# Routing matmuls two product groups later, and the first expert weight split ahead of the gathers

**Trace summary.** The page is one execution under the profiler, slowest core; times in us unless marked ns, Lnnn a source line. Parts: engine busy times, 40 slices in busy tenths (PEclk is TensorE's granted clock), DMA queues, the critical chain, the costliest instruction groups (busy, mean ns, idle before and its releaser), DMA issues.

```text
span 441.6 us, 12194 instructions
## 1 busy us (share of the span) xinstructions
PE 422.3 (96%) x5292; PEld 339.5 (77%) x5292; DVE 240.8 (55%) x464; ACT 155.9 (35%) x228; POOL 200.0 (45%) x192
## 2 busy tenths in 40 slices
PE   4999999999999998999999999999999999999893
PEld 2877888878888887788877877888778888787672
DVE  2775744635446567614346257257064666767376
ACT  4443252433333322425113311313665666830000
POOL 3646047564530346376003343000998777735710
PEclk9999999999999999999999999999999999999997
DMA  7932005020000002040201301104567878724753
GB/s 281 402 136 95 2 1 194 4 96 3 3 3 1 3 4 96 4 156 13 85 0 73 119 1 50 48 1 143 191 244 247 258 256 280 259 102 144 202 163 104
DMA packets 15869, 49.36 MB, mean 112 GB/s; under 512 B 2465, under 2 KB 2881, under 8 KB 13121
## 3 DMA queue, kind: packets, MB, share of 16 engines
q1 hardware_dynamic: 12352, 38.02, 24.3%
q0 software_dynamic: 2880, 9.44, 6.9%
q10 hardware_dynamic: 576, 1.05, 0.7%
HBM read 39.06 MB, written 9.44 MB: 110 GB/s over the span
## 4 chain that ended last, share of the span: by engine, by line
PE 89%; DVE 3%; issue 3%; POOL 3%; DMA 1%; ACT 0%; POOLq 0%; DVEq 0%
PE bank L416 24%; PE bank L418 22%; PE bank L417 22%; PE bank L507 4%; PE bank L533 3%; PE bank L589 2%; PE bank L462 2%; PE bank L605 2%; POOL w_lo L1148 2%; PE bank L576 2%; PE bank L567 2%; PE bank L516 1%; PE bank L753 1%; PE bank L472 1%; PE bank L478 1%
## 5 line engine op out<-in xcount | busy, mean ns | idle before, releaser
L1148 POOL TENSOR_TENSOR w_lo<-w_stage,w_hi 128x512 fp32r<-128x512 f32 x48 | 62.7, 1338 | 16.8 <-ACT w_hi L872 16.8
L416 PE MATMUL bank<-xt_hi,w_hi 128*128 128x512 f32 x160 | 66.7, 417 | 0.5 <-issue 0.5
L418 PE MATMUL bank<-xt_hi,w_lo 128*128 128x512 f32 x160 | 62.7, 392 | 0.0
L417 PE MATMUL bank<-xt_lo,w_hi 128*128 128x512 f32 x160 | 62.4, 390 | 0.0
L1176 POOL TENSOR_TENSOR p_rows<-p_rows,row_inv 128x512 f32<-128x512 f32 x16 | 16.7, 1044 | 76.1 <-DVE row_inv L1429 76.1
L900 ACT ACTIVATE q_t<-bank,bias_col 128x512 f32<-128x512 f32 x24 | 16.5, 687 | 74.6 <-PE bank L418 74.6
L416 PE MATMUL bank<-w_hi,xt_hi 128*128 128x512 f32 x96 | 38.9, 405 | 2.9 <-issue 1.6
L1276 POOL DMA_INDIRECT g_rows<-xn_rows_dram,row_token x20 | 20.6, 1029 | 42.2 <-DVE row_token L1708 33.2
L418 PE MATMUL bank<-w_hi,xt_lo 128*128 128x512 f32 x96 | 37.5, 391 | 0.0
L417 PE MATMUL bank<-w_lo,xt_hi 128*128 128x512 f32 x96 | 37.5, 390 | 0.0
L416 PEld LDWEIGHTS bank<-xt_hi,w_hi 128*128 128x128 f32 x160 | 30.1, 188 | 7.8 <-issue 2.3
(11 more groups left out here) (194 smaller groups left out, 910.2 us busy)
## 6 DMA issues: line engine op xcount, KB each, us to landing
w_stage<-weights_dram SPq DMA_DIRECT2D x9, 1024.0 KB, 5.1
y_rows_dram<-y_rows SPq DMA_DIRECT2D x20, 256.0 KB, 3.6
w_stage<-w_experts_dram SPq DMA_DIRECT2D x4, 1024.0 KB, 5.6
e_stage<-w_experts_dram SPq DMA_DIRECT2D x4, 1024.0 KB, 5.6
c_stage<-ctx_tail_dram SPq DMA_DIRECT2D x3, 1024.0 KB, 5.0
x<-x_in_dram SPq DMA_DIRECT2D x2, 1024.0 KB, 12.4
xn_rows_dram<-xn SPq DMA_DIRECT2D x8, 256.0 KB, 2.0
b_exp<-b_experts_dram SPq DMA_DIRECT2D x8, 256.0 KB, 5.4
```

The lines of the kernel that those rows point to most:

```text
L416: pe.matmul(out, l_hi(c), r_hi(c), start=(c == 0), stop=False)
L417: pe.matmul(out, l_hi(c), r_lo(c), start=False, stop=False)
L418: mm = pe.matmul(out, l_lo(c), r_hi(c), start=False, stop=(c == KC - 1))
L1148: ins = pool.tensor_tensor(w_lo[:, k, c, :], stage[:, c, :], w_hi[:, k, c, :].bitcast(F32), ALU.subtract)
```

**Starting point.**

| what | value |
|---|---|
| median of the runs | 443.93 us |
| profiled execution: time, span | 443.45 us, 441.6 us |
| busy, TensorE / VectorE / ScalarE / GpSimd | 96% / 55% / 35% / 45% |
| TensorE granted clock over the span | 0.994 |
| share of the chain that ended last, TensorE | 89% |
| 20 gathers, issue to landing, min / median / max | 4.1 / 6.7 / 8.1 us |
| key groups ("fk", 0, 3) and ("fk", 1, 0), start of their evacuations by ScalarE | 310.97, 313.69 us (2.72 apart) |
| VectorE's one-hot tiles complete | 305.22 us |
| high part of ("ex", 0) complete on ScalarE | 308.90 us |

**Reference program.**

```python
qkv = (x @ W_qkv + b_qkv).reshape(B, S, 3, H, hd)
q, k, v = (qkv[:, :, 0], qkv[:, :, 1], qkv[:, :, 2])
attn = softmax(jnp.einsum('bqhd,bkhd->bhqk', q, k) / jnp.sqrt(hd))
attn_out = jnp.einsum('bhqk,bkhd->bqhd', attn, v).reshape(B, S, D)
gate = jax.nn.softmax(x @ W_gate + b_gate, axis=-1)
top_g, top_i = jax.lax.top_k(gate, TOP_K)
combine = jnp.sum(jax.nn.one_hot(top_i, E) * top_g[..., None], axis=2)
expert_out = jnp.einsum('bsd,edf->bsef', x, W_experts) + b_experts
moe_out = jnp.einsum('bsef,bse->bsf', expert_out, combine)
return attn_out + moe_out
```

**Modification.** Three moves, with no work added or taken away. On TensorE the two groups ("fk", 0, 3) and ("fk", 1, 0) go ahead of the routing matmuls. On ScalarE the evacuation of ("fk", 1, 2) goes ahead of the high part of ("ex", 1). On GpSimd the low part of ("ex", 0) goes ahead of the wait for the list of tokens and the first four gathers.

```diff
                 features(("fk", 0, 1))
                 features(("fk", 0, 2))
 
+                features(("fk", 0, 3))
+                features(("fk", 1, 0))
                 pe.wait_ge(sem["placed_done"], 2)
                 for t in range(NT):
                     for k in range(2):
                         mm = pe.matmul(bank[7][:, 0:NR], at_low[:, t, k, :], at_high[:, t, k, :],
                                        start=(t == 0 and k == 0), stop=(t == NT - 1 and k == 1))
                 mm.then_inc(sem["place_mm"], 1)
-                features(("fk", 0, 3))
-                features(("fk", 1, 0))
                 features(("fk", 1, 1))
                 features(("fk", 1, 2))
...
             act.wait_ge(sem["place_mm"], 1)
             block_keys(0)
             out_t(("fk", 1, 1), 5, k_t)
+            out_t(("fk", 1, 2), 5, k_t)
             split_w(("ex", 1))
-            out_t(("fk", 1, 2), 5, k_t)
             gathered_hi(0)
...
             for t in range(4, NT):
                 tile_std(2, t)
+            split_w(("ex", 0))
...
             for i in range(4):
                 gather(i)
-            split_w(("ex", 0))
             split_w(("ex", 1))
```

**Predicted.** The prediction took TensorE to bound the stretch and added about 1 us of waiting for the first gathers: 443.9 + 1.1 = 445.0 us, range 443.6 to 446.7.

**After the run.** Change in run time: +1.3%.

The changed kernel takes 449.38 us, the median of four runs (448.13 to 450.16), against 444.01 us for the kernel before (four runs): 1.0127 times, 95% interval 1.0094 to 1.016. On a second chip it took 449.05 against 443.99 us, 1.0123 (1.0069 to 1.0177). The change makes the kernel about 5 us slower, where about 1 us was forecast.

The account below looks back on a forecast made before the run.

Parts of the forecast that it names:

- TensorE bounds the stretch and waits for nothing at the routing matmuls: Routing stage to first expert tile: TensorE's only gap is 0.82 us; routing matmuls start at 306.21 without waiting, no gain.
- the slack of the gathers goes from 5 us to about zero: First gather, issued near 314.7 instead of 309.20, lands near 319.8 if it takes 5.1 us; TensorE wants it at 320.03.
- GpSimd's split ahead of the gathers costs them little or nothing by itself: The 5.07 us split of the first expert weight fills GpSimd's idle time, from about 309 to 314, before the gathers.
- the first gather would land in 6.3 us, 7.7 at most: Beside two 1 MB loads the first gather takes 5.1 to 7.7 us, taken as 6.3; TensorE waits about 1 us.
- TensorE loses only the wait: At the first gathered tiles TensorE waits about 1 us and, being full afterwards, does not win it back.
- the gap of 0.82 us ahead of the first expert matmul: Before 324.71 TensorE waits for the evacuation ending at 324.62, not the split that ended at 319.48; the gap stays.
- the strongest way to the faster side, 443.1 us: The 0.82 us gap is the split after all and gathers land in time; faster by over 0.2% had chance 0.07.
- the other items move inside slack: The change's remaining moved work shifts within slack; no cost was added for it.

**Why the prediction was wrong.**

The prediction said 445.0 us (443.6 to 446.7); the kernel took 449.38. The direction was right, the size was not. Of the 4.4 us between them, about 2.6 is a wait for the first gathers that was put at 1.1 us and measured 3.65, and 1.6 is a fall of TensorE's clock that was not in the sum.

**Main cause.** The first gathers reach TensorE 3.65 us late, and the idle time costs another 1.60 us of lower clock. Together 5.25 us of the 5.4 us lost. What makes the gather that late is the meeting of two moves: the routing matmuls, 5.4 us later, start the second weight's load and the gathers late, and GpSimd's earlier split lets the third weight's load be issued at 316.03 instead of 320.21, beside those gathers. With all three moves kept and that one load held until the gathers had landed, the first gather took 6.5 us instead of 9.1, the wait was 1.09 instead of 3.65, the clock did not fall, and the kernel took 445.99 us (1.0069 times the kernel before, against 1.0127). From the last attention product ahead of the turn to the first expert matmul it then took 7.07 us; the changed kernel takes 11.01 and the kernel before 5.69. So 1.4 us of the loss in this stretch stay with the late routing and one load beside the gathers, and the third weight's load adds 3.9. Each move without the other costs less there: with the routing matmuls put back the wait was 1.54 us (the kernel took 446.06 us), with GpSimd's split put back it was 1.10 us at that place, but with 3.2 us of waits further on (448.11 us).

**That TensorE bounds the stretch and waits for nothing at the routing matmuls: right.** The move could win nothing there, and it won nothing: TensorE has no wait at them before or after.

**That the slack of the gathers goes from 5 us to about zero: right.** The gather was issued at 315.32, forecast 314.7, in an execution that ran 0.69 us later from before 304 us on; TensorE came to the turn at 320.79 against 320.03.

**That GpSimd's split ahead of the gathers costs them little or nothing by itself: right.** The first gather is issued 4.39 us ahead of the last attention product with the split ahead of the gathers, and 4.39 us with the split put back behind them.

**That the first gather would land in 6.3 us, 7.7 at most: wrong, and the step that failed most.** The two loads beside it had been seen, but the gather's time was taken from other gathers of the kernel before. The slowest of those took 8.1 us, more than the 7.7 that bounded the sum, and stood beside one load and smaller transfers. Here two loads of 1 MB were issued within 1.1 us, and the gather took 9.1 us. From 319.3 to 322.3 us the weight queue moved 113 packets (0.90 MB) and the gathers' queue 87 (0.30 MB), on DMA engines that were busy all the time, at 404 GB/s from 318 to 324 us. The Trainium skill, DMA: Bandwidth & Descriptors, section "Issuing engines are not separate DMA queues", says that DMAs issued by different engines run on the same 16 DMA engines and interleave with each other. The trace agrees: between 320.32 and 321.32 us 32 packets of the weight queue and 30 of the gathers' queue moved. The bytes could have been counted: 2.1 MB of weights and 1.05 MB of the four gathers, at 404 GB/s (the kernel before moves 408 between 328 and 330 us), are 7.8 us of full DMA engines. Behind an issue at 314.93 all of it can't have moved before 322.7, and TensorE wants its first tiles at 320.8. This is an estimate from sizes and the measured rate, and it bounds the last gather and not the first; but the first one landed, at 324.4, only when 1.02 of the gathers' 1.05 MB had moved. In the kernel before it landed with 0.52 MB moved; the runs don't say why it came so late among the four here.

**That TensorE loses only the wait: wrong.** The clock was left out of the sum. The granted clock was 1.00 up to the wait and 0.50, the lower of its two levels, from about 325.4 to 328.8 us behind it, and seven matmuls there started 0.43 us apart instead of 0.23. With fourteen matmuls that nothing reads put into the wait, the clock stayed at 1.00 and the way from the turn to the first expert matmul shrank from 6.28 to the old 4.68 us. Behind the shorter waits at this place in the other runs, 1.09 us with the third load held, 1.10 with the split put back and 1.54 with the routing put back, the clock stayed at 1.00. The Trainium skill, TensorE: Matmul & The Clock Gate, section "What's actually happening", has it that "the default state is throttled, and activity releases the throttle"; this trace agrees as far as it goes, 0.50 after the idle time and 1.00 where the fillers ran.

**That the gap of 0.82 us ahead of the first expert matmul is ScalarE's evacuation and not the weight split: right.** After the change the first expert's split ends at 314.68, 16 us ahead of that matmul, and the gap is still 0.82; the evacuation that starts at 329.93 for 0.69 us ends 0.10 us ahead of it. So the strongest way to the faster side, 443.1 us, was closed.

**That the other items move inside slack: not quite.** With the ScalarE move alone the seventh gather landed later (342.67 us against 339.41) and TensorE waited 1.43 us for it; that kernel took 445.06 us, 0.9995 to 1.0069 times the kernel before, so a loss of time is not shown. In the full change no such wait is seen, as TensorE comes to that turn 5 us later.

Open: why a first gather with one load 0.4 us ahead of it took 5.1 and 5.0 us when issued near 309 us (the kernel before, and the ScalarE move alone), and 6.5 when issued at 314 to 315 (third load held, and split put back). Open too is the part from the first expert matmul to the end, which took between 115.4 and 118.5 us in seven traces and 119.6 with the split put back; it has waits of up to 2.3 us ahead of the second attention product (L589) that the profile gives no releaser for. This spread is as large as half of the loss, so a single execution says little about the time of a kernel.

**What to carry to other kernels.**

When a step moves later, list every transfer that starts from it or from its neighbours and add up their bytes: a gather that would land just in time alone is late when weight loads are issued with it (9.1 us instead of 6.5 here), and a prefetch that is not needed yet can wait for it. Holding it has its own price, as ScalarE then waited 2.64 us for the weight. Price an idle stretch of TensorE not by its length alone: 3.65 us of waiting cost 5.25 here, where waits of 1.1 to 1.5 us were followed by no fall of the clock. Work that is pulled forward on an in-order engine stands in front of what follows there, even when the engine looks idle: with the routing matmuls in their old place, GpSimd's split held the gathers back by 4.8 us.

**What the runs showed of the hardware that was not expected.**

- The first gather of 256 KB took 5.0 to 6.5 us with one 1 MB load beside it and 9.1 us with two, while the 1 MB load issued 0.4 us ahead of it took 4.7 us in the kernel before and 4.6 in the changed one: the load in front was not slowed, the gather was, and so was the load 0.7 us behind it (8.2 us). Two loads are not the only way there: later gathers of the same kernels, beside one load and stores of results, took up to 9.3 us.
- The first packet of the gathers' queue was seen 3.6 us after the first gather's issue in the kernel before and 4.4 us after it in the changed one. By then the weight queue of the changed kernel had moved 1.3 MB, so part of the load issued 0.7 us behind the gather had got ahead of it.
- An idle time of 3.65 us on TensorE was followed by a granted clock of 0.50 from about 325.4 to 328.8 us; idle times of 1.09 to 1.54 us at the same place by none.
